# Pairing images in the short attention product and transposing whole normalised rows, with the high and low parts taken apart after the transpose

**Trace summary.** How to read it: one execution, slowest core, us unless ns; L and a number is a source line. 1 busy time by engine, 2 the same in 40 slices (tenths; PEclk the granted TensorE clock), 3 DMA queues, 4 the chain that set the end, 5 groups by cost and what they waited for, 6 DMA issues and landing times.

```text
span 109.2 us, 2134 instructions
## 1 busy us (share of the span) xinstructions
PE 103.5 (95%) x699; PEld 94.9 (87%) x699; DVE 73.3 (67%) x233; ACT 54.0 (49%) x127; POOL 34.5 (32%) x70
## 2 busy tenths in 40 slices
PE   6999999978999998999899999999999999999990
PEld 2489979858988887898799999999999999999990
DVE  0048999828642867983290799479998888848631
ACT  0050544992469324577566787539556454411100
POOL 6002697508975965554247100000000000000000
PEclk9999999999999999999999999999999999999999
DMA  2999578994043273000015000668894000000004
GB/s 45 378 396 372 148 187 276 313 345 156 8 75 123 40 218 132 0 0 0 6 18 174 0 3 14 217 213 259 254 265 132 6 0 0 0 0 0 6 25 142
DMA packets 8060, 13.50 MB, mean 124 GB/s; under 512 B 1985, under 2 KB 4834, under 8 KB 7922
## 3 DMA queue, kind: packets, MB, share of 16 engines
q1 hardware_dynamic: 6098, 11.41, 33.5%
q10 hardware_dynamic: 1952, 1.97, 5.5%
HBM read 12.88 MB, written 0.49 MB: 122 GB/s over the span
## 4 chain that ended last, share of the span: by engine, by line
PE 67%; ACT 8%; POOL 7%; DMA 7%; ACTq 4%; DVE 3%; issue 2%; DVEq 0%
PE ps L463 40%; PE ps L683 8%; PE ps L688 7%; DMA xw_raw<-in_x_w 7%; POOL moe_lo L961 5%; PE ps L685 4%; ACTq L360 3%; PE ps L508 3%; ACT v_tok L804 2%; PE ps L557 2%; PE ps L593 2%; POOL xw_lo L961 1%; ACTq L369 1%; ACT xT L771 1%; ACT moe_hi L781 1%
## 5 line engine op out<-in xcount | busy, mean ns | idle before, releaser
L463 PE MATMUL ps<-xT,moe_hi 128*128 128x256 f32 (+5 forms) x168 | 39.6, 304 | 0.6 <-ACT xT L771 0.5
L463 PE MATMUL ps<-xT,moe_lo 128*128 128x256 f32 (+5 forms) x112 | 32.6, 299 | 0.0
L463 PEld LDWEIGHTS ps<-xT,moe_hi 128*128 128x128 f32 (+2 forms) x168 | 28.3, 185 | 1.4 <-issue 1.1
L822 ACT ACTIVATE wide<-ps,small_sb 128x256 f32<-128x256 f32 (+3 forms) x28 | 14.2, 506 | 19.0 <-PE ps L463 18.8
L463 PEld LDWEIGHTS ps<-xT,moe_lo 128*128 128x128 f32 (+2 forms) x112 | 20.8, 185 | 0.0
L1237 DVE SCALAR_TENSOR_TENSOR wide<-ps,small_sb,wide 128x256 f32<-128x256 f32 (+1 forms) x18 | 9.3, 517 | 8.0 <-PE ps L463 7.9
L683 PE MATMUL ps<-down_sides,hid_hi 128*128 128x384 f32 (+1 forms) x45 | 13.3, 354 | 0.0
L685 PE MATMUL ps<-down_sides,hid_lo 128*128 128x192 f32 (+1 forms) x45 | 11.3, 251 | 0.0
L961 POOL TENSOR_TENSOR moe_lo<-moe_raw,moe_hi 128x512 fp32r<-128x512 f32 (+1 forms) x8 | 9.6, 1218 | 4.9 <-ACT moe_hi L781 4.9
L488 PEld LDWEIGHTS ps<-patch_sb 128*128 128x128 f32 (+1 forms) x60 | 9.8, 188 | 1.0 <-DMA patch_sb<-in_patch_w 0.6
L488 PE MATMUL ps<-patch_sb 128*128 128x192 f32 (+1 forms) x60 | 10.6, 335 | 0.0
(11 more groups left out here) (113 smaller groups left out, 175.6 us busy)
## 6 DMA issues: line engine op xcount, KB each, us to landing
moe_raw<-in_moe_w SPq DMA_DIRECT2D x6, 512.0 KB, 3.8
patch_sb<-in_down_w SPq DMA_DIRECT2D x1, 1344.0 KB, 8.8
patch_sb<-in_patches ACTq DMA_DIRECT2D x5, 192.0 KB, 5.4
patch_sb<-in_patch_w SPq DMA_DIRECT2D x2, 288.0 KB, 4.0
patch_sb<-c_dram SPq DMA_DIRECT2D x2, 222.0 KB, 3.4
xw_hi<-c_dram SPq DMA_DIRECT2D x2, 222.0 KB, 3.6
small_sb<-in_small SPq DMA_DIRECT2D x1, 422.5 KB, 3.6
patch_sb<-in_patches ACTq DMA_DIRECT2D x1, 384.0 KB, 7.6
```

The lines of the kernel that those rows point to most:

```text
L463: last = pe.matmul(o, a, b, start=(i == 0), stop=(i == len(terms) - 1))
L822: act.activation(prod[0:r, u % T_SLOTS, 0:n], gate_ps(u), ACT.Silu, bias=col("gate_b")[0:r, m:m + 1]).then_inc(s_silu, 1)
```

**Starting point.**

- time, median of 2: 111.79 us (111.49 to 112.09)
- time of the profiled execution: 111.11 us
- its span: 109.2 us
- TensorE matmul busy: 103.5 us, 95%
- VectorE busy: 73.3 us, 67%
- ScalarE busy: 54.0 us, 49%
- GpSimd busy: 34.5 us, 32%
- DMA, mean over the span: 124 GB/s
- granted TensorE clock: full in every slice

**Computes.**

```python
h = concat(cls, patches(x) @ W + b + pos)                  # (16, 37, 192)
q, k, v = split(layernorm(h) @ w_qkv.T)                    # 12 heads of 16
q, k = q / sum_tokens|q|, k / sum_tokens|k|                # per head and image
h = h + (q @ (k.T @ v)) @ w_proj.T + b_proj                # k.T @ v is 16x16 per head
y = layernorm(h)
c = route(y)                                               # 16 experts, top 2 of 4 groups, top 4 experts
h = h + sum_e c[e] * ((silu(y @ gW[e]) * (y @ uW[e])) @ dW[e]) + shared(y)   # inner 96, shared 192
```

**Patch.**

- The 64 features left over: two images share one product. Their two masked 64x64 blocks stand on the diagonal of a 128x128 tile whose other corners are zero (`kv_pairs`), and q of the even image stands in rows 0 to 63, of the odd one in rows 64 to 127 (`q_pairs`). `k_tok` holds the first 64 features of k a second time. The masks, the copies of q and of the attention's output are written in two halves for it.
- The norms: VectorE ends at a scale and a bias for each row, ScalarE writes the normed rows, TensorE turns them whole in two blocks (features 0 to 127 and 64 to 191), ScalarE copies the high part out of PSUM, and VectorE subtracts it from PSUM for the low part. GpSimd no longer takes part in the split. Of the five matmuls of a product, the third is the first to wait for the low part of x.
- Orders: the small layout loads go ahead of the expert weights; the first mask goes ahead of the inverse of the sums; the second half of the first 128 features is attended as 3 and 5 images with the pairs between; the two idle products go; the first two tiles of the second norm share one PSUM bank and are copied together; one expert split on GpSimd moves behind two inverse roots; and the low part of the q, k, v weights is made wholly by GpSimd.

```diff
-SPLIT_AT = {3: 6, 5: 7}
+SPLIT_AT = {4: 6, 5: 7}
...
+            lay_out()
             for c in range(CHUNKS):
...
-                    lay_out()
...
-        turn_bank = [2, 3, 2, 7, 4] + [2, 3, 4, 5, 6]
+        turn_bank = [2, 3, 2, 7, 4] + [2, 2, 5, 6, 4]
+        turn_col = [0, 0, 0, 0, 0] + [0, 256, 0, 0, 0]
...
                 for i, (w, part) in enumerate(terms):
+                    if i == 2 and lows:
+                        pe.wait_ge(s_xT_lo, lows)
                     a, b = (x(part), w) if tokens_are_weights else (w, x(part))
                     last = pe.matmul(o, a, b, start=(i == 0), stop=(i == len(terms) - 1))
...
+                pe.wait_ge(s_normed, t + 1)
+                if t == NT + 4:
                     pe.wait_ge(s_h2, NT)
                 if t == 2:
-                    pe.wait_ge(s_xT, 1)
+                    pe.wait_ge(s_xT_lo, 1)
                 if t == 3:
                     wait_kv_tok(pe, 0)
                 if t == 4:
                     pe.wait_ge(s_qk_summed, 1)
-                for i in range(3):
-                    last = pe.transpose(ps[:, turn_bank[t], 128 * i:128 * i + n],
-                                        split_f[0:n, t % 3, 128 * i:128 * i + 128], ident[0:n, 0:n])
+                for i, c in enumerate((0, TAIL)):
+                    at = turn_col[t] + 128 * i
+                    last = pe.transpose(ps[:, turn_bank[t], at:at + n],
+                                        normed[0:n, t % 3, c:c + 128], ident[0:n, 0:n])
                 last.then_inc(s_turned, 1)
...
-            def attend(j, m):
+            def attend(j, bank, images=(0, HALF_I)):
+                attend_wait(j, 0)
+                for i in range(*images):
                     im = HALF_I * j + i
-                    if i == 0 or im % 3 == 0:
-                        pe.wait_ge(s_blocks, OUTERS.index(im // 3) + 1)
-                    last = pe.matmul(ps[0:n, 6 + m, TOK * i:TOK * (i + 1)],
-                                     kv_blocks[:, im, c:c + n],
-                                     qT[:, m, TOK * im:TOK * (im + 1)], start=True, stop=True)
+                    pe.wait_ge(s_blocks, OUTERS.index(im // 3) + 1)
+                    last = pe.matmul(ps[:, bank, TOK * i:TOK * (i + 1)], kv_main[:, im, :],
+                                     q_main[:, TOK * im:TOK * (im + 1)], start=True, stop=True)
                 last.then_inc(s_attn, 1)
+            def attend_pairs(j):
+                attend_wait(j, 1)
+                for i in range(HALF_P):
+                    p = HALF_P * j + i
+                    pe.wait_ge(s_blocks, OUTERS.index((2 * p + 1) // 3) + 1)
+                    last = pe.matmul(ps[:, 7, TOK * i:TOK * (i + 1)], kv_pairs[:, p, :], q_pairs[:, p, :],
+                                     start=True, stop=True)
+                last.then_inc(s_attn, 1)
...
             def project(t):
                 a, n = TILES[t]
-                half = 1 if a + n <= HALF_T else 2
-                pe.wait_ge(s_attn_taken, 2 * half)
+                pe.wait_ge(s_attn_taken, 2 if a + n <= HALF_T else 4 if a + n <= HALF_T + TOK * FIRST_IMAGES else 5)
...
             turn(1)
+            turn(2)
             kv(0)
-            turn(2)
             kv(1)
...
-            attend(0, 0)
+            attend(0, 6)
             kv(5)
-            attend(0, 1)
+            attend_pairs(0)
             outer(3)
             project(0)
             outer(4)
             project(1)
             outer(5)
-            attend(1, 0)
-            attend(1, 1)
-            keep_warm(2, 5)
+            pe.wait_ge(s_blocks, OUTERS.index(4) + 1)
+            attend(1, 3, (0, FIRST_IMAGES))
+            attend_pairs(1)
+            attend(1, 6, (FIRST_IMAGES, HALF_I))
+            turn(5)
             project(2)
-            turn(5)
+            turn(6)
             project(3)
-            turn(6)
             project(4)
...
                 if step == 4:
-                    turn(8)
+                    turn(9)
...
                     gate(step)
-                    if step == 4:
-                        turn(9)
+                    if step == 3:
+                        turn(8)
...
-            def high_of(t):
+            def norm_of(t):
                 n = TILES[t % NT][1]
-                act.wait_ge(s_normed, t + 1)
+                h = h_tok if t < NT else h2_tok
+                act.wait_ge(s_rstd, t + 1)
                 if t >= 3:
                     act.wait_ge(s_turned, t - 2)
-                act.activation(split_tok[0:n, t % 3, 0:D], normed[0:n, t % 3, :], ACT.Copy).then_inc(s_tok_hi, 1)
+                act.activation(normed[0:n, t % 3, :], h[0:n, t % NT, :], ACT.Identity, scale=root[0:n, t, 4:5],
+                               bias=root[0:n, t, 5:6]).then_inc(s_normed, 1)
             def take_xT(t):
                 a, n = TILES[t % NT]
                 act.wait_ge(s_turned, t + 1)
-                turned = ps[:, turn_bank[t], 0:384].rearrange("p (i t) -> p i t", i=3)
-                act.activation(xT[:, :, a:a + n], turned[:, :, 0:n], ACT.Copy).then_inc(s_xT, 1)
+                turned = ps[:, turn_bank[t], 0:256].rearrange("p (i t) -> p i t", i=2)
+                act.activation(xT[:, 0:2, a:a + n], turned[:, :, 0:n], ACT.Copy).then_inc(s_xT, 1)
+            def take_xT_pair():
+                act.wait_ge(s_turned, NT + 2)
+                turned = ps[:, turn_bank[NT], 0:512].rearrange("p (t i n) -> p t i n", t=2, i=2)
+                act.activation(xT[:, 0:2, 0:256].rearrange("p i (t n) -> p t i n", t=2), turned,
+                               ACT.Copy).then_inc(s_xT, 2)
...
+            def take_pairs(j, done):
+                act.wait_ge(s_attn, done)
+                to = attn[0:TAIL, 1, HALF_T * j:HALF_T * (j + 1)].rearrange("p (i s t) -> p i s t", s=2, t=TOK)
+                for side in range(2):
+                    last = act.activation(to[:, :, side, :],
+                                          ps[TAIL * side:TAIL * (side + 1), 7, 0:HALF_P * TOK].rearrange(
+                                              "p (i t) -> p i t", t=TOK), ACT.Copy)
+                last.then_inc(s_attn_taken, 1)
...
-            high_of(3)
             copy_kv(0)
-            high_of(4)
+            norm_of(3)
+            norm_of(4)
             copy_kv(1)
             take_xT(3)
...
             copy_kv(5)
             split_moe(2)
-            take_attn(0, 1)
+            take_pairs(0, 2)
             split_moe(3)
             split_moe(4)
             split_moe(5)
...
-            take_attn(1, 0)
-            high_of(5)
-            take_attn(1, 1)
-            high_of(6)
-            take_xT(5)
-            take_xT(6)
-            high_of(7)
+            take_attn(1, 3, 3, (0, FIRST_IMAGES))
+            norm_of(5)
+            take_pairs(1, 4)
+            take_attn(1, 6, 5, (FIRST_IMAGES, HALF_I))
+            norm_of(6)
+            take_xT_pair()
+            norm_of(7)
             silu(0)
             scores_of(0)
             silu(1)
             take_xT(7)
-            high_of(8)
+            norm_of(8)
             silu(2)
-            high_of(9)
+            norm_of(9)
...
             pool.wait_ge(s_zero, 1)
             root_of(0)
             root_of(1)
-            low_tok(0)
             root_of(2)
             pool.wait_ge(s_xw_hi, 1)
             low_xw(*XW_SPLITS[0], 0)
-            low_tok(1)
+            low_xw(*XW_SPLITS[0], 1)
             root_of(3)
-            low_tok(2)
             pool.wait_ge(s_xw_hi, 2)
             low_xw(*XW_SPLITS[1], 0)
+            low_xw(*XW_SPLITS[1], 1)
             root_of(4)
-            low_xw(*XW_SPLITS[1], 1)
-            low_tok(3)
-            low_tok(4)
...
-            for m in range(2, FIRST_SPLITS):
+            for m in range(2, FIRST_SPLITS - 1):
                 split_moe(m)
             root_of(5)
             root_of(6)
-            low_tok(5)
-            low_tok(6)
-            root_of(7)
-            root_of(8)
-            low_tok(7)
-            root_of(9)
-            low_tok(8)
-            low_tok(9)
+            split_moe(FIRST_SPLITS - 1)
+            for t in range(NT + 2, 2 * NT):
...
-            def norm(h, new=None, old=None):
                 if new is not None:
+                    for t in ahead:
+                        low_xT(t)
+                if between:
+                    between()
-                    y_at = mark(dve.tensor_scalar(root[0:k, old, 4:5], root[0:k, old, 3:4], g, None, ALU.mult))
-                    if old >= 3:
-                        dve.wait_ge(s_tok_lo, old - 2)
-                    dve.wait_ge(s_dve, y_at)
-                    hrow = (h_tok if old < NT else h2_tok)[0:k, old % NT, :]
-                    dve.tensor_scalar(normed[0:k, old % 3, :], hrow, mean_var[0:k, old, 0:1], root[0:k, old, 4:5],
-                                      ALU.subtract, ALU.mult).then_inc(s_normed, 1)
```

(106 more changed lines are left out.)

81 lines of the change are left out of this document (37 added, 44 removed).

**Outcome.** The kernel now needs 0.65% more time.

The changed kernel takes 111.88 us (median of 43), the kernel before 111.31 us (median of 42 beside it): a ratio of 1.0065, 95% interval 1.0045 to 1.0085. The change lost about 0.6 us where 2.8 us were forecast as a gain.

The account below looks back on a forecast made before the run. TensorE, without idle time from 65 us, was taken as the bound; earlier gains from mask, attention and freed path, less the give-back, sum to about -2.8 us, 109.0 us. Faster by over 2% had 0.66, within 2% 0.25, slower 0.09.

Parts of the forecast that it names:

- TensorE is full from 65 us on and an earlier win reaches the end in full: TensorE has no idle time from 65 us, so the gain must be won earlier and then reaches the end in full.
- The wait for the first attention mask: TensorE's 1.03 us idle at 24.87 us waits for the mask, held by layout loads; moving them gains about 1.0 us.
- The attention: Second half: sixteen products of 3.03 us become twelve of about 2.3; the first half saves perhaps 0.25 us more.
- The first gate product: The experts' first product, at 44.62 us before, comes 3 to 3.5 us earlier, with the third projection's path freed of GpSimd splits.
- The give-back in the second norm: Before the second token part, the last three tiles pass one hop more after the transpose; 0.5 us is taken off.
- the way to the other side: VectorE's in-order list holds TensorE at both norms, 0.5 to 1 us at several gates: about 113 us; slower had 0.09.

**Why the prediction was wrong.**

The main cause of the measured outcome: the change gains about 0.9 us by loading the attention masks earlier, and loses about 1.1 us by one line that it moved in the second norm, where VectorE now multiplies the first up product of the experts ahead of the last tile's rows. At full clock the kernel before with the loads moved alone takes 110.07 us against 110.98; the changed kernel takes 111.57, and 110.47 with that one line moved back. 0.9 gained, 1.1 lost and 0.4 lost by all the rest (110.47 less 110.07) make the +0.6 us that was measured (111.57 less 110.98). The rest was not taken apart.

**That TensorE is full from 65 us on and an earlier win reaches the end in full** held. TensorE waits last at the start of the second token part, where the experts' products go on to the last 336 tokens; from there to the end of the span it is 57.0 us before and 57.1 us after. What failed is where the win was read: at the first gate product of the experts, ten products ahead of that place.

**The wait for the first attention mask, put at 1.0 us,** held. The profile names a ScalarE copy as what ended TensorE's 1.03 us of idle time ahead of the second outer product; the code says the mask, and the mask waited for the layout loads. With the loads moved alone the kernel takes 0.990 of its time before (0.987 to 0.993), and the second outer product starts at 23.76 instead of 24.87 us.

**The attention, put at 0.7 us for the second half and 0.25 for the first,** was right for the first half and mis-sized for the second. The estimate took 0.19 us as the price of any of the sixteen products, a mean of wide ones and narrow ones. In the changed kernel's timeline of TensorE the four paired products of the first half (L596) take 0.81 us until the next product:

```profile
31.61 0.98 PE L596 MATMUL ps<-wide 128*128 128x37 f32 x8
32.42 0.89 PE L566 MATMUL ps<-v_tok,hid 112*128 112x384 f32 x2
```

that is 0.20 us each (32.42 less 31.61, by four), where the eight narrower ones that they replace took 1.05 us, 0.13 each (32.49 to 33.54 us in the trace before): 0.24 us saved. The second half, from its first product to the next instruction, went from 2.96 us (37.57 to 40.53) to 2.84 (37.16 to 40.00). In all some 0.4 us was saved and not 0.95. The output of a pair also has to be copied in two pieces, and the first projection now waits 0.46 us for them: of the 1.19 us that TensorE is ahead at the second outer product 0.52 is left there (34.10 us against 34.62), where with the loads moved alone it is 1.17 (33.45).

**The first gate product, put 3 to 3.5 us earlier by the mask, the attention and a freed path to the third projection together,** came 1.85 us earlier, and 1.28 us of it come with the layout loads alone (43.34 us against 44.62). With the loads alone the third projection starts at 40.12 us, earlier than the 40.48 us of the whole change. GpSimd was cleared away there, but ScalarE's list then held the place for up to 0.4 us: its copy of the pairs ends at 40.43 us, 0.4 us after TensorE's last attention product, and stands behind the normed rows of a tile, ahead of which ScalarE waited 1.08 us for VectorE. The normed rows are now ScalarE's, 0.55 us for a tile with a scale and a bias for each row, against 0.36 us for the plain copy of the same shape before. The Trainium skill ("ScalarE: Activation LUTs", What ACT_TABLE_LOAD costs) says that each such operand adds about 93 ns; the 0.19 us between the two rows agree with two of them.

**The give-back in the second norm, put at 0.5 us for one hop more after the transpose,** is the step that failed worst. Between the first gate product and the second token part the change gave back 2.2 us (1.85 us ahead at the one, 0.36 us behind at the other). The prediction saw the longer chain of hops, and it named VectorE's list as the way to the other side (with ten more subtractions, where the trace has eighteen), but it didn't walk through the list: the multiplication of the first up product with its silu was moved ahead of the rows of the norm's last tile, that silu stands behind the normed rows of the third tile (tile 7) on ScalarE, and those stand behind a scale that VectorE makes after 0.85 us of subtractions for the first two tiles. So VectorE waited 1.04 us with the last tile's rows behind it. With the multiplication moved back the time fell by 1.1 us; with silu and scores ahead of the normed rows as well, an order that the kernel before didn't have either, by 1.35. Even then 1.05 us were given back between the two places, twice the 0.5: the hop was under-sized too. TensorE waits there for the normed rows, for a product of VectorE and, 0.52 us at the second token part, for VectorE's last subtraction. With the second norm's subtractions left out and the orders kept, VectorE still waited 1.05 us for the silu, yet TensorE no longer waited at the second token part, and the time fell by 0.8 us at the lower clock. So the two causes lie on one path, and what they cost together was not run. The Trainium skill ("DVE: scalar operands, raw-bit mode, write accounting and state across instructions", section 5) calls VectorE's queue one in-order queue; the trace agrees, the last tile's rows start at 46.71 us, right behind the multiplication that waited.

**That the whole change would be worth more than its cheapest part** was the hidden assumption. With the multiplication moved back and silu and scores ahead it takes 110.22 us, and the kernel before with only the loads moved takes 110.07, a difference inside the scatter of single executions: pairs, whole transposes and the cleared GpSimd together brought nothing at the end in any form that was run. With the loads alone TensorE was 1.28 us ahead at the first gate product and still 1.29 at the second token part (50.87 us against 52.16).

**The clock** was in no step of the prediction. Of the changed kernel's recorded executions 22 of 44 show a mean granted clock of about 0.985, of the kernel before 16 of 54, and at the lower clock both take about 0.9 to 1.0 us more. That is some 0.2 us of the mean difference; at either clock alone the changed kernel is 0.5 to 0.6 us slower, so the clock isn't the main cause. The two idle products, which the change had taken away, did not bring it back: with them put back ahead of the third projection six of twelve executions still had the lower clock. Why the clock falls more often in the changed kernel stays open; that the loads moved alone showed it in none of ten executions may be chance.

**What to carry to other kernels.**

Read a gain at the last place where the bounding engine waits before it runs full, not at the first product behind the changed stage; here 1.85 us ahead became 0.36 us behind within ten products. When work moves to an engine with an in-order list, write the list down with what each entry waits for: an early entry that waits for another engine holds everything behind it, and moving one line was worth 1.1 us. And take a bundle of changes apart: one reordered load was worth 0.9 us, and the rest of the bundle nothing, even with its lists reordered.

**What the runs showed of the hardware.**

TensorE's granted clock fell from 2.4 to 1.2 GHz without an idle gap in the record: in three profiled variants it fell between 39.3 and 39.8 us, during or right after twelve attention products of 37 columns with TensorE recorded busy throughout, and was full again at 42.8 to 43.2 us. The projections that took 0.92 us at full clock took 1.65 us there. In the changed kernel's own profiled execution the same twelve products left the clock at full, so what decides it stays open. A subtraction out of PSUM on 64 partitions took as long as one on 128 (0.29 us against 0.28 for 128 columns, 0.42 against 0.42 for 256), so splitting a piece by partitions doubled its cost on VectorE. A float32 matmul of 37 columns took 0.20 us with 128 weight columns and 0.13 us with 64, in sequences of four and eight in the first half of the attention.
